# A transformer decoder layer on one core: the o-product moved between scores and weighted values, the Gram product on two output halves

### What is the reference?

```python
x = _layernorm(x + attention(x))            # 32 query heads, 8 key/value heads of 128, weights of 4 bits
x = _layernorm(x + cross_attention(x, ctx)) # 8 heads of 64, linear attention
x = _layernorm(x + ffn(x))                  # ternary weights, 512 -> 2048 -> 512

# attention
q, k = rope(x @ Wq), rope(x @ Wk); v = x @ Wv
attn = softmax(where(causal, q @ k.T / sqrt(128), min))
out = (attn @ v) @ Wo

# cross attention
qh = softmax(Wq q, axis=channel of the head) * 64 ** -0.5
kh = softmax(Wk k, axis=token)
context = einsum('bhdn,bhen->bhde', kh, Wv v)
out = einsum('bhde,bhdn->bhen', context, qh)
out = Wo out + bo
out = out / norm(out) * g * sqrt(64)
```

### Which lines change?

On TensorE, the block of the o-product of step n-3 now stands ahead of the block of the weighted values of step n-2. In the cross stage the four partial products of a Gram column tile, which were summed in one output of 64 partitions, are now two sums of two: one in partitions 0 to 63, one in 64 to 127, issued in turn. Nothing adds the halves up by itself: u is stored twice, once in each half, so that the following product with u (L949) runs over 128 rows and adds them. The copy of the Gram product (L1089) is 128 partitions high, and folding u in the preparation has 16 products where it had 8.

```diff
@@ prepare_block, tensor
             for h in range(XH):
                 cols = slice(h * XD, (h + 1) * XD)
-                last = nc.tensor.matmul(u_ps[:, cols], wv[:, cols], wo[:, cols], start=True, stop=True)
+                for half in range(2):
+                    last = nc.tensor.matmul(u_ps[half * XD:(half + 1) * XD, cols], wv[:, cols], wo[0:XD, cols],
+                                            start=True, stop=True)
@@ attention_block, tensor
                     last.then_inc(scored, 1)
-                if live(n, 2, STEPS):
-                    pe.wait_ge(pt_copied, n - 1)
-                    reached(pe, c_lo_done, n - 2)
-                    gv = (g - 2) % NV
-                    for b in range(2):
-                        rows = slice(b * S, (b + 1) * S)
-                        last = nc.tensor.matmul(pv[:, b, 0:GH * S], v_rows[rows, gv, :], probs_t[rows, :],
-                                                start=True, stop=True)
-                    last.then_inc(weighed, 1)
                 if live(n, 3, STEPS):
                     go = (g - 3) % GROUPS
                     pe.wait_ge(c_lo_done, n - 2)
...
                     last.then_inc(o_done, 1)
+                if live(n, 2, STEPS):
+                    pe.wait_ge(pt_copied, n - 1)
+                    reached(pe, c_lo_done, n - 2)
+                    gv = (g - 2) % NV
+                    for b in range(2):
+                        rows = slice(b * S, (b + 1) * S)
+                        last = nc.tensor.matmul(pv[:, b, 0:GH * S], v_rows[rows, gv, :], probs_t[rows, :],
+                                                start=True, stop=True)
+                    last.then_inc(weighed, 1)
@@ cross_block
-        g_t = sb("g_t", [XD, XH * XD], F32)
+        g_t = sb("g_t", [P, XH * XD], F32)
-        gm = ps("gm", [XD, D], F32)
+        gm = ps("gm", [P, D], F32)
@@ cross_block, tensor
-                    for j in range(NT):
-                        last = nc.tensor.matmul(gm[:, tk * P:(tk + 1) * P], c_t[:, bk, j * XD:(j + 1) * XD],
-                                                e_t[:, bk, j, tk * P:(tk + 1) * P],
-                                                start=(j == 0), stop=(j == NT - 1))
+                    for r in range(NT // 2):
+                        for half in range(2):
+                            j = half * (NT // 2) + r
+                            last = nc.tensor.matmul(gm[half * XD:(half + 1) * XD, tk * P:(tk + 1) * P],
+                                                    c_t[:, bk, j * XD:(j + 1) * XD],
+                                                    e_t[:, bk, j, tk * P:(tk + 1) * P],
+                                                    start=(r == 0), stop=(r == NT // 2 - 1))
```

More of the change, by code:

```diff
@@ L84, in prepare_block @@
         scale_ps = [ctx.enter_context(nc.psum_tensor(f"scale_ps{k}", [P, 1536], F32)) for k in range(2)]
-        u_ps = ctx.enter_context(nc.psum_tensor("u_ps", [XD, XH * XD], F32))
+        u_ps = ctx.enter_context(nc.psum_tensor("u_ps", [P, XH * XD], F32))
         w_in = [sem(f"w_in{k}") for k in range(NI)]
@@ L281, in _ @@
             act.dma_start(wv[:], ins["wv"]).then_inc(small_in, 16)
-            act.dma_start(wo[:], ins["wo"]).then_inc(small_in, 16)
+            act.dma_start(wo[0:XD, :], ins["wo"]).then_inc(small_in, 16)
             act.dma_start(keep["half_of"][:], ins["half_of"]).then_inc(small_in, 16)
@@ L1373, in decoder_layer @@
         hold(whole, "wqk_lo", [P, 2, XH * XD], F16)
-        hold(whole, "u", [XD, XH * XD], F32)
+        hold(whole, "u", [P, XH * XD], F32)
         hold(whole, "bo", [P, 1], F32)
```

### What does the profiler show before the change?

The page is one execution under the profiler, slowest core; times in us unless marked ns, Lnnn a source line. Parts: engine busy times, 40 slices in busy tenths (PEclk is TensorE's granted clock), DMA queues, the critical chain, the costliest instruction groups (busy, mean ns, idle before and its releaser), DMA issues. The chain is left out here.

```text
span 1144.9 us, 25062 instructions
## 1 busy us (share of the span) xinstructions
PE 997.5 (87%) x9098; PEld 655.9 (57%) x9104; DVE 811.4 (71%) x1443; ACT 500.2 (44%) x1274; POOL 353.3 (31%) x298
## 2 busy tenths in 40 slices
PE   3253699999989899999999978999999996999997
PEld 1010677777666677666767745666666663444443
DVE  7686587878747588887888857788898873443434
ACT  2254234343423343334333327777788762430330
POOL 2498222222212232222222224444555441000000
PEclk9999999999999999999999998999999997999999
DMA  9581122222111022231222303121111110000000
GB/s 305 187 316 61 57 93 65 86 73 83 57 52 52 25 86 83 73 111 37 87 78 85 103 29 89 56 66 60 64 28 40 64 43 10 1 1 28 10 1 37
DMA packets 43637, 82.41 MB, mean 72 GB/s; under 512 B 5712, under 2 KB 14288, under 8 KB 43568
## 3 DMA queue, kind: packets, MB, share of 16 engines
q1 hardware_dynamic: 41904, 80.22, 21.1%
q10 hardware_dynamic: 1664, 1.28, 0.4%
HBM read 70.99 MB, written 10.49 MB: 71 GB/s over the span
## 5 line engine op out<-in xcount | busy, mean ns | idle before, releaser
L508 PE MATMUL pj<-keep_xt_hi,keep_weights 128*128 128x128 f16 x2560 | 224.5, 221 | 28.9 <-PEq L70 16.9
L508 PEld LDWEIGHTS pj<-keep_xt_hi,keep_weights 128*128 128x128 f16 x2560 | 200.6, 99 | 46.3 <-issue 26.3
L508 PE MATMUL pj<-keep_xt_lo,keep_weights 128*128 128x128 f16 x1280 | 220.6, 221 | 0.0
L742 POOL TENSOR_TENSOR rot<-by_cos,by_sin 128x640 f32<-128x640 f32 x64 | 98.6, 1541 | 316.1 <-DVE by_sin L628 302.4
L550 PE MATMUL oacc<-keep_weights,c_hi 128*128 128x512 f16 x512 | 156.3, 388 | 1.6 <-DVE keep_x_out L679 1.6
L508 PEld LDWEIGHTS pj<-keep_xt_lo,keep_weights 128*128 128x128 f16 x1280 | 126.3, 99 | 0.0
L730 ACT ACTIVATE probs<-probs,neg_max 128x64 f32<-128x64 f32 x256 | 85.8, 336 | 83.6 <-DVE neg_max L642 83.5
L628 DVE TENSOR_TENSOR by_sin<-pj,keep_sin 64x640 f32<-64x640 f32 x128 | 105.2, 822 | 1.7
L712 ACT ACTIVATE probs_t<-tr 128x256 f32<-128x256 f32 x64 | 24.5, 383 | 178.9 <-PE tr L522 178.9
L1141 POOL TENSOR_TENSOR p_q<-p_q,q_rcp 128x512 f32<-128x512 f32 x64 | 66.8, 1044 | 105.5 <-DVE q_rcp L988 101.9
L550 PE MATMUL oacc<-keep_weights,c_lo 128*128 128x512 f16 x256 | 98.5, 385 | 0.0
(11 more groups left out here) (180 smaller groups left out, 2276.1 us busy)
## 6 DMA issues: line engine op xcount, KB each, us to landing
ffn_in<-in_ffn_w SPq DMA_DIRECT2D x96, 256.0 KB, 3.0
keep_weights<-in_w_int SPq DMA_DIRECT2D x32, 640.0 KB, 5.7
ternary_scratch<-q_out SPq DMA_DIRECT2D x48, 128.0 KB, 1.7
keep_ffn_q<-ternary_scratch SPq DMA_DIRECT2D x24, 256.0 KB, 4.1
x_res<-in_x_rows SPq DMA_DIRECT2D x8, 256.0 KB, 3.5
x_scratch<-keep_x_out SPq DMA_DIRECT2D x8, 256.0 KB, 2.0
ffn_in<-in_c_rows SPq DMA_DIRECT2D x8, 256.0 KB, 2.8
keep_x_raw<-x_scratch SPq DMA_DIRECT2D x8, 256.0 KB, 3.7
```

Of the source, the lines that this page charges most:

```text
L508: last = nc.tensor.matmul(pj[:, cols], w[:, g, k, cols], xs[:, k * P:(k + 1) * P], start=(k == 0 and part == 0), stop=(k == KT - 1 and par ...
L742: nc.gpsimd.tensor_tensor(rot[:].rearrange("p (b h q) -> p h b q", b=2, h=GH + 1), by_cos[:].rearrange("p (h b q) -> p h b q", h=GH + 1, b=2),
```

### How long did it take before?

| what | us |
|---|---|
| time, median of 3 | 1146.69 |
| profiled execution, its own time | 1146.67 |
| its span in the trace | 1144.9 |
| PE (TensorE matmul) busy | 997.5 |
| DVE (VectorE) busy | 811.4 |
| ACT (ScalarE) busy | 500.2 |
| POOL (GpSimd) busy | 353.3 |
| cross stage, 800 to 850 us: PE busy | 48.93 of 50 |
| cross stage, 800 to 850 us: DVE busy | 43.21 of 50 |
| cross stage, 800 to 850 us: ACT busy | 40.49 of 50 |
| Gram product L923, 512 matmul instructions: PE busy | 69.5 |
| the same, its 512 weight loads (PEld) | 54.2 |
| one slot's Gram product in the timeline, 8 instructions | 1.09 |

### What was expected?

The prediction took TensorE as nearly always busy in attention and the cross stage (48.93 of 50 us there), with VectorE setting the pace in quantising steps. 1146.7 less 9 (attention) and 17 (Gram) gave about 1121 us, range 1105 to 1138.

### Faster or slower?

The kernel after the change takes 1170.85 us (median of 4 runs, 1168.98 to 1172.2), the kernel before it 1147.62 us on the same chip; the ratio is 1.02, with a 95% interval of 1.0174 to 1.0226. The change made it slower by about 23 us, where a gain of about 26 us was forecast.

A forecast was written before the change was run, and what follows sets the result against it.

The forecast's parts named there:

- The bubble before the weighted values is worth 0.3 us in each of 40 steps, 12 us.: Attention, TensorE: the o-product hides the wait for ScalarE's copy of turned probabilities, 0.3 us in 40 non-quantising steps, 12 us.
- In the 24 quantising steps nothing is gained and 0.1 us lost each.: Attention: VectorE sets the pace in these steps, so no gain and 0.1 us lost per step, 2.4 us.
- The slack on ScalarE is used up almost exactly.: Attention: with the later eviction ScalarE is free for the exponentials near 505.5, where it now starts them at 505.41.
- The forecast's own case for a slower kernel, 1152 us: Gram loads stay at 106 ns, late eviction delays every step by 0.1 us or more: about 1152 us; chance slower 0.05.
- The Gram halves overlap, 1.09 to about 0.68 us a slot.: Cross stage, TensorE: overlapping halves save 0.4 us in each of 64 slots, 26 us at most.
- That weight loads would set the pace, at about 0.6 us for eight: Cross stage, Gram product: halves overlap until the eight half-size float32 weight loads, about 0.6 us, limit them.
- Two thirds of that, 17 us, reach the end.: Cross stage: of 26 us at most, 17 us count, as VectorE is busy and the key chain nearly fills a slot.
- The doubled fold in the preparation costs nothing.: Preparation: the extra products for folding u cost nothing, since TensorE waits there.

### Why was the prediction wrong?

The measured outcome: 1170.85 against 1147.62 us, slower by 2.0%, where 1121 us had been forecast, with 1105 to 1138 us as the range. The main cause is that the o-product, 2.6 us of work for TensorE, no longer stands behind the weighted values. It used to cover the time in which ScalarE and VectorE work on what TensorE needs next. With the exchange alone, without the Gram change, the kernel was 35.2 us slower than before. With the old order put back only in the last step of each tile this fell to 24.7 us, with steps 3 and the drain put back too to 15.6 us, and with step 0 as well to 10.8 us. So 24 of the 64 steps and the drain carry 24.4 of the 35.2 us. Part of this is TensorE's clock, which fell behind the new idle time to 0.50, the 1.2 GHz level: where it fell at a tile boundary, the step took 1.4 to 1.6 us more than with the same wait at full clock. With the exchange alone it fell at four more boundaries than before, and in step 3 of two tiles, where it cost 1.5 to 1.7 us; that makes some 9 of the 35.2 us, an estimate from these figures.

Point by point:

- *The bubble before the weighted values is worth 0.3 us in each of 40 steps, 12 us.* The bubble went away, but the term was four times too large: a steady step went from 8.12 to 7.92 us, and only 13 intervals between steps became 0.2 to 0.3 us shorter, 2.9 us in sum. **This is where the prediction failed:** it costed the middle of the pipeline and multiplied by the number of steps. It never asked what follows the block that was now last, in the steps where the next block is not free to start. At a tile boundary the projection waits for the split of x. TensorE then stood idle for 2.7 to 3.8 us between the last weight load and the next, against 0.6 to 2.8 us before. At the boundary near 250 us the granted clock fell to 0.50, the 1.2 GHz level, for some 6 us afterwards. The boundary intervals grew by 9.9 us in sum. At three boundaries the same wait was met by both clocks: the step took 8.3 to 8.4 us before the change, 8.9 to 9.2 us after it at full clock, and 10.4 to 10.8 us after it where the clock fell. In step 3 the tile's first o-product waits for VectorE's reading of the old sum, and the weighted values now wait with it: 7.1 us. The drain, the four steps behind the last tile, grew from 17.9 to 23.8 us; with the exchange alone it was 21.1 us.
- *In the 24 quantising steps nothing is gained and 0.1 us lost each.* In the ordinary ones nothing was lost: 8.41 us before and after. But the tiles that quantise lost at step 0, at step 3 and at their boundary, as the others did, and more in step 0: up to 1.7 us where tiles 1 and 2 lost 0.6 us.
- *The slack on ScalarE is used up almost exactly.* This was read in one quantising step, where VectorE is late because it quantises, and it holds there. It was taken for all steps. In the first step of a tile VectorE is ahead, and there the exponentials waited 1.7 us behind the eviction (read where only the steps around it were back in the old order); the intervals behind step 0 are 9.2 us longer in sum, at full clock. With the old order in step 0 too, most of the wait moved on to step 1 (+6.1 us). The forecast's own case for a slower kernel, 1152 us, had named this delay, by 0.1 us or more in every step, together with Gram weight loads that stay at 106 ns. The delay came, but in few steps and much larger; the loads did not stay, they took 52 ns each. The chance that I gave to a slower kernel, one in twenty, was far too low.
- *The Gram halves overlap, 1.09 to about 0.68 us a slot.* The time was right, 0.66 us. That weight loads would set the pace, at about 0.6 us for eight, was not: the eight took 0.42 us.
- *Two thirds of that, 17 us, reach the end.* Too much: 11.2 us in the trace of the whole change, and 7.7 us (ratio 0.9934, 0.9909 to 0.9958) when the Gram change ran alone, whose cross stage gained 11 us as well but began 2.3 us late. TensorE's waits for ScalarE grew in exchange: for the copy of the turned queries from 2.1 to 11.2 us, for the key exponentials from 2.8 to 9.3 us, the same in both kernels. The term left out was ScalarE's part in a slot; I had weighed VectorE's and the key chain alone.
- *The doubled fold in the preparation costs nothing.* The traces agree within their spread: the first o-product starts at 145.3 us before and at 145.9 us after, and at 144.2 to 146.6 us in the kernels whose fold was not doubled.

What stays open: of the last 10.8 us of the exchange the intervals name the moved wait of step 1 (6.1 us), step 6, in which VectorE also makes the layer norm's statistics (2.6 us), and step 2 (1.5 us); steps 3 to 4 gave 2.5 us back. None of these was undone by itself, and with attention's order untouched single traces already differ by up to 1.9 us in such a sum. Nor did a run set the clock by itself: the one with 20 matmuls in the wait held it up at six boundaries of seven, but TensorE restarted late at five, and the kernel took 1184.75 us. Its price above rests on the same boundary in different kernels.

### What carries over to other kernels?

In an in-order queue the last block of a step is the cover for whatever the first block of the next one waits for. Before a block is moved forward, look at the steps that aren't like the others (tile boundary, first use of an accumulator, first and last steps), and read there what the work now last would leave uncovered. A gain of 0.2 us in each steady step does not pay for one idle stretch per tile that also drops the clock. And a slack that is read in one kind of step holds for that kind only: where another engine is ahead, the same later eviction holds up what stands behind it.

### What did the runs show of the hardware?

- With the exchange and 20 matmuls more in the body of its loop, TensorE restarted 1.58 to 2.13 us after the last thing it needed, at five of seven tile boundaries, where 0.13 us is the rule, and paused once more some 3 us later. The weight loads of that run, with the idle time before them:

```profile
250.38 0.11 PEld L508 LDWEIGHTS pj<-keep_xt_hi,keep_weights 128*128 128x128 f16 x2 [1.98 <-issue]
...
253.37 0.11 PEld L508 LDWEIGHTS pj<-keep_xt_hi,keep_weights 128*128 128x128 f16 x2 [0.97 <-issue]
```

  The Gram change alone, which leaves attention's order untouched, shows it too, with 0.38 to 1.37 us at three boundaries. So does the kernel before the change at one (2.17 us, its interval of 11.99 us) and the changed kernel at two (1.16 and 0.64 us). TensorE's loop runs over tiles 1 to 6, and in all ten kernels these late starts lie only at its five turns, never at the boundary that enters it or the one that leaves it. Their number goes with the packets of the instruction queue q8: no late start at 33 packets (two kernels), one at 42 (three, that before the change among them), one or two at 51, two at 69 (the changed kernel), three and five at 78. By the Trainium skill, "Runtime: NRT & Kernel Launch", section on the mechanics of instruction fetch, a taken branch whose target isn't among the pages held makes the engine wait for a fetch. That fits where these waits lie and the packets that go with them; no run was made to test it. A change elsewhere in the program can so go with a microsecond or two at a turn of a loop whose body it leaves as it was.
- TensorE idle for 3.37 us at a boundary was followed by a granted clock of 0.50. The length of the idle time does not decide it alone. In the changed kernel TensorE stood still for 2.34 us at four boundaries; the mean clock of the interval stayed at 1.00 at three and was 0.84 at one. With the exchange, but the old order in the last step of each tile, it was idle for 2.04 us at two boundaries in a row; the clock stayed at 1.00 at the first, and the mean was 0.83 at the second. Behind the same wait at the same boundary, the step took 1.4 to 1.6 us more when the clock fell.
- The operation by which VectorE makes the low half of x (L609) took 0.74 us before the change, and 1.28 us where it was moved forward to run beside GpSimd's rotary sum (L742, 245.11 to 246.65). Whether the neighbour is the reason was not tested.
